# Eleven pairs instead of twelve in the early tile plan, and the last stage's first loads inside the tile loop

## The edit

The early plan covers 25 tiles of pairs 0 to 10 instead of 28 tiles of pairs 0 to 11. From the same formulas follow 15 open tiles mixed with the half ones, as before, and 7 closing full tiles instead of 4 (`CLOSED` is 49 instead of 52). The padding rows are written from tile 14 on instead of 17. The first two pieces of rows (pairs 0 to 3) are issued by SyncE inside the tile loop ahead of the load of tile 55. The rest of the eleven pairs follows the loop, and the first store comes after all row loads. ScalarE scales pair 0 inside its loop and pair 1 before the last tile's square root; pair 2 comes behind it. Rows of pairs live in other tiles of SBUF, so that the early ones don't lie on weights in use. One subtraction of the early plan stands earlier in VectorE's order. GpSimd's order and TensorE's order are as they were.

```diff
-PAD_AT = 17
+PAD_AT = 14
-PIECES = ((0, 1), (1, 1), (2, 2), (4, 2), (6, 2), (8, 2), (10, 2), (12, 1), (13, 1), (14, 2))
-STORES = ((0, 4), (4, 4), (8, 4), (12, 2), (14, 2))
+PIECES = ((0, 2), (2, 2), (4, 2), (6, 2), (8, 2), (10, 1), (11, 1), (12, 2), (14, 2))
+STORES = ((0, 4), (4, 4), (8, 2), (10, 2), (12, 2), (14, 2))
-EARLY, EARLY_PAIRS = 28, 12
+EARLY, EARLY_PAIRS = 25, 11
+ROWS_AT = 6
+WEIGHTED_AT = GRID - 1
+BACK_AT = CLOSED + 6
...
-        y1 = [group_of(stk32, 3072), group_of(vxf, 0), group_of(kqf, 0), group_of(stk32, 0)]
-        y2 = [group_of(stk32, 4608), group_of(vxf, 1536), group_of(hf, 0), group_of(stk32, 1536)]
+        y1 = [group_of(vxf, 0), group_of(kqf, 0), group_of(cxs[:, :, :].rearrange("p i c -> p (i c)"), 0), group_of(stk32, 0)]
+        y2 = [group_of(vxf, 1536), group_of(hf, 0), group_of(xns[:, 2:6, :, :].rearrange("p i t d -> p (i t d)"), 0), group_of(stk32, 1536)]
...
+                if g == BACK_AT:
+                    scattered_below(CLOSED)
+                    rows_back(0)
+                    rows_back(1)
                 load(g)
...
-            scattered_below(CLOSED)
-            for i in range(EARLY_PIECES):
+            for i in range(2, EARLY_PIECES):
                 rows_back(i)
-            store(0)
             scattered_below(GRID)
             for i in range(EARLY_PIECES, len(PIECES)):
                 rows_back(i)
-            for i in range(1, len(STORES)):
+            for i in range(len(STORES)):
                 store(i)
...
             for t in range(9, GRID):
                 step_b(t + 1, t)
-            weighted(0); step_b(-1, GRID); weighted(1); weighted(2); step_b(-1, GRID + 1)
-            for q in range(3, PAIRS):
+                if t >= WEIGHTED_AT:
+                    weighted(t - WEIGHTED_AT)
+            step_b(-1, GRID); weighted(GRID - WEIGHTED_AT); step_b(-1, GRID + 1)
+            for q in range(GRID - WEIGHTED_AT + 1, PAIRS):
                 weighted(q)
```

More of the change, by code:

```diff
@@ L73 @@
 CLOSED = GRID - TAIL
-assert OPEN + TAIL + EARLY == FULL and TAIL > 0 and EARLY_PAIRS % GROUP == 0
+assert OPEN + TAIL + EARLY == FULL and TAIL > 0
+ROWS_AT = 6
+WEIGHTED_AT = GRID - 1
+BACK_AT = CLOSED + 6
 def tile_order():
@@ L253, in early_fusion @@
         nm1 = ring("nm1_", 3, [P, TILES])
-        xn = ring("xn", 10, [P, TILES, D])
+        xns = sb("xns", [P, 10, TILES, D])
+        xn = [xns[:, i, :, :] for i in range(10)]
         xT = ring("xT", 2, [P, COLS])
@@ L266, in early_fusion @@
         pex = [[pexs[i][:, m, :, :] for m in range(MERGED)] for i in range(2)]
-        cx = [ring(f"cx{i}_", 2, [P, COLS]) for i in range(2)]
+        cxs = sb("cxs", [P, 4, COLS])
+        cx = [[cxs[:, 2 * g + i, :] for i in range(2)] for g in range(2)]
         rden = sb("rden", [P, TILES * HEADS])
@@ L364, in early_fusion @@
         xb = [room(4352, (2, D)), flat0[:, 4096:4096 + 2 * D].rearrange("p (c d) -> p c d", c=2)]
-        xs = [xn[(EARLY_PAIRS - 6 + i) % 10][:, :, :].rearrange("p t d -> p (t d)")[:, 0:2 * ROW].rearrange("p (c d) -> p c d", c=2) for i in range(6)]
+        xs = [xn[(ROWS_AT + i) % 10][:, :, :].rearrange("p t d -> p (t d)")[:, 0:2 * ROW].rearrange("p (c d) -> p c d", c=2) for i in range(6)]
         stat4 = sb("stat4", [P, 2, 6])
@@ L501, in load @@
                 if g < 6:
-                    after(sp, d_sum, EARLY_PAIRS - 6 + g)
+                    after(sp, d_sum, ROWS_AT + g)
                 after(sp, b_z, g - 6)
@@ L520, in load_weights, with scattered_below, rows_back @@
                              ).then_inc(ws_in[g % WEIGHTS], 16)
+            def scattered_below(stop):
+                for i in range(RESULTS):
+                    last = stop - 1 - (stop - 1 - i) % RESULTS
+                    sp.wait_ge(ye_out[i], 16 * blocks_to(last, chunks(last) - 1, RESULTS))
+            results = expert_d.rearrange("(w q p t) d -> w q p t d", w=2, p=P, t=GROUP * TILES)
+            def rows_back(i):
+                q, n = PIECES[i]
+                at = q % GROUP * TILES
+                for w, dst in enumerate((y1, y2)):
+                    sp.dma_start(dst[q // GROUP][:, at:at + n * TILES, :], results[w, q // GROUP, :, at:at + n * TILES, :]
+                                 ).then_inc(c_in[i], 16)
             load_weights(0)
@@ L544, in _ @@
                     pad(g - PAD_AT)
[L546 to L558, removed]
             def store(i):
@@ L1338, in slots, with count_early @@
                 dve.tensor_copy(slot[p % 6][:, :], slf[:, :]).then_inc(d_slot, 1)
+            def count_early():
+                after(dve, d_rank, EARLY_PAIRS - 1, 2)
+                dve.tensor_tensor(cnt12[:, :], base[EARLY_PAIRS % 2][:, :], ecap[:, :], ALU.subtract).then_inc(plan_step, 1)
             def plan_early():
-                after(dve, d_rank, EARLY_PAIRS - 1, 2)
                 n8 = ntl[:, 1, :]
-                dve.tensor_tensor(cnt12[:, :], base[EARLY_PAIRS % 2][:, :], ecap[:, :], ALU.subtract).then_inc(plan_step, 1)
                 dve.wait_ge(plan_step, 1)
@@ L1589, in _ @@
             reduce_max(15, 1); top_index(10); reduce_max(15, 2); stats2(12); moments2(12); reduce_max(15, 3); choices(10)
-            lead(10); onehot(10); weight_y(12); ranks(10); select(10); slots(10); reduce_max(15, 4); top8(11)
+            lead(10); onehot(10); weight_y(12); ranks(10); count_early(); select(10); slots(10); reduce_max(15, 4); top8(11)
             reduce_max(15, 5); stats3(12); top_index(11); choices(11); moments3(12); onehot(11); denom(13)
```

## What the kernel has to compute

```python
h = tokenise(x)                                  # 16x16 patches, two noisy linears, mish gate
h = concatenate([h, txt], axis=1)                # (32, 192, 128)
h = h + attention(layernorm(h))                  # 8 heads, residual, layer norm inside
xf = layernorm(h).reshape(-1, 128)               # 6144 tokens
gate_vals, idx = top_k(xf @ router_w, 2)
gates = softmax(gate_vals)
out = 0
for e in range(8):
    y = layernorm(xf + relu(xf @ w1[e] + b1[e]) @ w2[e] + b2[e]) * gamma[e] + beta[e]
    out = out + sum(where(idx == e, gates, 0)) * y
h = h + out
```

## Baseline

| what | before |
|---|---|
| time, median of 3 (lowest to highest) | 522.23 us (522.14 to 523.07) |
| the profiled execution's own time | 522.49 us |
| its span in the profile | 520.7 us |
| mean granted TensorE clock | 0.994 |
| TensorE busy | 477.7 us (92%) |
| VectorE / ScalarE / GpSimd busy | 419.1 / 363.0 / 307.1 us |
| indirect DMAs of GpSimd, rows of pairs (L1727) | 96, mean 996 ns |
| mean DMA rate | 174 GB/s |

### One profiled run, no edit

One profiled execution on the slowest core, in us unless ns is written; L12 is line 12 of the kernel. 1 busy time (PEld: TensorE's weight loads), 2 busy tenths in 40 slices (PEclk: granted clock), 3 DMA queues, 4 the chain that ended last, 5 costly groups with the idle time before them and its releaser, 6 DMA issues.

```text
span 520.7 us, 15481 instructions
## 1 busy us (share of the span) xinstructions
PE 477.7 (92%) x4636; PEld 377.0 (72%) x4636; DVE 419.1 (80%) x1711; ACT 363.0 (70%) x834; POOL 307.1 (59%) x447
## 2 busy tenths in 40 slices
PE   3779899999999999999989899999998999999975
PEld 3656556666666576667666799999998999999732
DVE  5887877999997898878755679899986888888765
ACT  5466557878776868675866587875776777877572
POOL 2352102534677887888787585777777775554520
PEclk9999999999999999999999999999999999999989
DMA  5255842413395242465213756787966988886598
GB/s 147 82 163 174 242 145 68 112 47 69 93 286 182 81 126 89 136 180 149 81 48 126 211 176 180 216 219 223 269 198 198 287 256 247 248 235 179 185 332 257
DMA packets 73396, 90.41 MB, mean 174 GB/s; under 512 B 9070, under 2 KB 57106, under 8 KB 73314
## 3 DMA queue, kind: packets, MB, share of 16 engines
q1 hardware_dynamic: 52466, 66.43, 45.1%
q0 software_dynamic: 6416, 12.93, 7.0%
q10 hardware_dynamic: 14432, 10.06, 6.3%
HBM read 63.25 MB, written 30.79 MB: 181 GB/s over the span
## 4 chain that ended last, share of the span: by engine, by line
PE 50%; POOL 16%; issue 14%; DVE 7%; DMA 5%; ACT 3%; SPq 3%; ACTq 1%; POOLq 0%; DVEq 0%
PE sbk L996 15%; POOL sorted_d L1727 9%; PE avb L1008 8%; PE mbk L1008 7%; DMA stk<-expert_d 3%; PE sbk L838 2%; PE mbk L871 2%; PE gen L819 2%; PE mbk L986 2%; DVE mx L1217 2%; PE sbk L898 2%; POOL rs L1713 1%; POOL kept L1704 1%; PE avb L913 1%; DMA xins<-in_xp 1%
## 5 line engine op out<-in xcount | busy, mean ns | idle before, releaser
L1727 POOL DMA_INDIRECT sorted_d<-pay,slot x96 | 95.6, 996 | 32.3 <-issue 26.1
L1217 DVE TENSOR_REDUCE mx<-mbk 128x4 f32<-128x768 f32 x96 | 91.2, 950 | 24.6 <-PE mbk L871 23.7
L659 ACT ACTIVATE pexs<-sbk 128x768 f32<-128x768 f32 x96 | 77.6, 809 | 28.2 <-PE sbk L898 26.4
L1741 POOL DMA_INDIRECT expert_d<-pexs,dest x70 | 69.9, 999 | 35.4 <-issue 17.0
L996 PE MATMUL sbk<-pexs 128*128 128x256 f32 (+1 forms) x224 | 50.5, 368 | 0.0
L707 ACT ACTIVATE pexs<-sbk,xins 128x256 f32<-128x256 f32 (+1 forms) x112 | 44.3, 462 | 8.8 <-PE sbk L996 5.4
L707 ACT ACTIVATE pexs<-sbk,w12s 128x256 f32<-128x256 f32 (+1 forms) x112 | 42.7, 450 | 9.9 <-PE sbk L996 9.1
L996 PE MATMUL sbk<-pexs,stk 128*128 128x256 f32 (+1 forms) x224 | 48.1, 358 | 0.5 <-issue 0.5
L1741 POOL DMA_INDIRECT expert_d<-xT,dest x33 | 33.0, 1001 | 17.5 <-DVE xT L1520 8.9
L996 PEld LDWEIGHTS sbk<-pexs 128*128 128x128 f32 x224 | 39.0, 190 | 3.9
L996 PEld LDWEIGHTS sbk<-pexs,stk 128*128 128x128 f32 x224 | 37.5, 191 | 4.3 <-issue 0.9
(11 more groups left out here) (278 smaller groups left out, 1254.5 us busy)
## 6 DMA issues: line engine op xcount, KB each, us to landing
stk<-pack_d SPq DMA_DIRECT2D x28, 512.0 KB
pexs<-pack_d SPq DMA_DIRECT2D x28, 512.0 KB, 4.8
stack_d<-kqs ACTq DMA_DIRECT2D x48, 192.0 KB
stk<-stack_d SPq DMA_DIRECT2D x64, 144.0 KB
xn<-sorted_d SPq DMA_DIRECT2D x47, 132.0 KB
pack_d<-in_w SPq DMA_DIRECT2D x16, 256.0 KB
xins<-in_xp SPq DMA_DIRECT2D x16, 128.0 KB, 3.4
hs<-in_txt SPq DMA_DIRECT2D x16, 128.0 KB, 2.6
```

Source lines behind the costliest of these rows:

```text
L659: act.activation(pex[p % 2][m][:, :, :], sbk[:, :, 0:COLS], ACT.Exp, scale=0.25).then_inc(a_pex, 1)
L1217: dve.tensor_reduce(dst, mbk[:, :, 0:COLS].rearrange("p h (c s) -> p h c s", c=2), AX.X, ALU.max).then_inc(d_mx, 1)
L1727: pool.indirect_dma_start(sorted_d[:, :], bass.IndirectOffsetOnAxis(ap=slot[p % 6][:, 2 * k + w:2 * k + w + 1], axis=0), pay[p % 6][:, k, ...
L1741: pool.indirect_dma_start(expert_d[:, :], bass.IndirectOffsetOnAxis(ap=dest[fin % DESTS][:, k:k + 1], axis=0), ye[fin % RESULTS][:, k, :], ...
```

## Forecast, written ahead of the run

The prediction took TensorE as the limit in the tile loop, with GpSimd's order fixing the last send. It summed 522.2 + 11.4 (wait) + 1.0 (clock) - 3.3 (end) = 531.3 us, predicting 531, range 526.5 to 534.5.

## On the chip

Slower: a run takes 2.3% more time than it did.

| | before | after |
|---|---|---|
| time, median of 6 runs each (lowest to highest) | 522.18 us (520.98 to 523.07) | 534.37 us (531.2 to 537.02) |
| ratio to before (95% interval) | 1 | 1.0231 (1.0187 to 1.0274) |
| span of the profiled execution | 520.7 us | 532.6 us |
| its mean granted clock | 0.994 | 0.982 |
| end of the last expert product (last L1008 before, last L1018 after) | 490.87 us | 504.28 us |

The changed kernel is 12.2 us slower. The page of the kernel after shows it before any row is read: busy times are nearly those of before, and in 40 slices there is one hole that all compute engines but GpSimd share, with the granted clock of TensorE low in the same place. Each digit is the busy share, or the clock, of a slice of 13.3 us in tenths.

The account below looks back on a forecast made before the run.

Parts of the forecast that it names:

- the main term: Tile loop, transpose of tile 25: its rows load only at about 394.5 us, putting 11.4 us more on the path.
- The smaller terms: Beside the 11.4 us at tile 25: 1.0 us lost to the clock and 3.3 us gained at the end.
- the loop would not start earlier: Start of the tile loop: gives nothing back, as TensorE comes from its last attention work, not the load of tile 0.
- The clock: TensorE idles nearly 13 us in one piece, so a lower granted clock may follow: 1 us, an estimate.
- the gain at the end: Last stage: earlier last scatter and row loads, with all stores queued behind them, give back 3.3 us and no more.
- The last scatter comes 1.6 us earlier: Last stage: without pair 2's 2.57 us wait ahead of the last square root, the last scatter comes some 1.6 us earlier.
- The last row loads can go about 2 us after the last scatter: Last stage: the last row loads, no longer behind the first store, go some 3.3 us earlier.
- The end follows the row loads: End of the kernel: all stores queue behind the last row loads, so their 3.3 us counts at the end.
- The way to the other side: Late sends come early enough for tile 25 at 384.5; only the end's gain stays, 519 us; chance of faster 0.05.

## Review

### Why the prediction was right, and where it missed

The forecast was a slowdown to 531 us, with 526.5 to 534.5 as the range. The kernel took 534.37 us, 0.13 us inside the upper edge: 12.2 us lost where 9.1 were forecast. The direction and the main term were right. The smaller terms all missed to the same side, so that the time still lay in the range is luck.

The main cause is the wait ahead of tile 25, and it was sized right. The early plan lets 25 instead of 28 tiles run before all token rows must be sent, but GpSimd's order, and with it the last send, stayed at about 392 us. TensorE, which reached tile 25 at 384.5 us in the kernel before, was ready for it at 385.6 us and waited 11.82 us for its rows. The forecast of 11.4 us more on the path is what the trace shows: the transpose moved by 12.92 us, and a wait of 1.50 us at tile 28 went away. That it fits to the tenth is luck: the last send was issued 0.91 us later than before and the load 0.63 us later, but the transpose followed the load after 2.31 us instead of 2.88. With the plan of 25 tiles alone, the end left as it was, the kernel took 534.3 us. With 25 tiles but the counts of all 12 pairs it took 534.4 us. With the changed kernel's ten late sends moved ahead of the scatters of tiles 13 to 17 it took 522.3 us, and the wait for the rows was gone.

That the loop would not start earlier held. The first transpose came 0.84 us earlier (290.10 against 290.94), but the second came 0.84 us later (295.48 against 294.64). Between them the first product took 3.58 us instead of 1.97, at a granted clock of 0.53 from 291.0 to 294.6 us, where it had been 1.00 before. Why the clock was low there was not tested.

The clock was put at 1 us as an estimate. It cost 1.5 us in the profiled run: the step after the wait took 5.23 us instead of 3.74, and the eight matmuls of its first product 3.13 us instead of 1.89. With the plan alone the same step took 1.3 us more still. The sign was right, the size low.

The step that failed is the gain at the end, forecast as 3.3 us. It was built on three sentences. The last scatter comes 1.6 us earlier: it did, to the tenth. The last row loads can go about 2 us after the last scatter, so 3.3 us earlier: in the changed kernel they went 4.3 us earlier, counted from the last product, with the first loads done by then and no store ahead of them. With only the order of scaling and stores changed they went only 0.7 us earlier, as the last scatter's rows landed late, with row loads in flight (that these hold it up is argued, not shown). The end follows the row loads: it did not. The profiled span gained 1.5 us there, and changing the order of the end alone gave 522.8 us against 522.25, no gain.

Nor can the new order claim these 1.5 us. With the plan of 25 tiles alone and the end's order left as it was, the time from the last product to the end of the span was 27.05 us in the profiled run, shorter than the 28.3 us of the changed kernel; before, it was 29.8 us. The plan itself moves the row loads: with its 7 closing full tiles instead of 4 they start 13.6 us before the end of the last product instead of 5.2. With 25 tiles and the counts of 12 pairs, which leave 4 closing tiles, they start 5.2 us before it, and the last stage takes 28.7 us. These are single profiled runs: the two with 4 closing tiles and the old order are 1.2 us apart, and the two with 7 closing tiles and the new order (28.3 us, and 27.4 us with the sends moved) 0.9 us. So the share of the plan isn't measured to the tenth, and whether the new order costs something is open; no run shows that it gains.

What sets the end in these traces is the DMA traffic. Windows of the kernel after show it (in the last two columns the busy share of the DMA engines and GB/s):

```profile
505.00:513.20 8.20, 5.80 (x18) 2.89 (x17) 7.08 (x27) 7.09 (x25) 5.38 (x6) 1.00 0.14 46
513.20:529.80 16.60, 10.54 (x30) 4.78 (x28) 10.82 (x38) 6.29 (x21) 0.00 (x0) 1.00 0.95 281
```

While the last scatters are awaited, the DMA engines are busy for 14% of the time. Then five pairs of rows (1.97 MB) and the whole output (3.15 MB) pass at 95% busy. This last stream of loads and stores takes 19.4 us, from 513.22 to the end at 532.6. Before, it began with the first store, 10.55 us after the last product, and took 19.3 us for four pairs and the output. In the changed kernel it begins 1.6 us earlier (8.94 us after the last product) and is no shorter, and so the end comes 1.5 us earlier. With the plan alone it began with the first store, 7.93 us after the last product, and took 19.1 us. No run changes the bytes of the stream alone, so this limit is read from the traces and not tested.

Not foreseen was a small cost of the loads put ahead of the load of tile 55: that load was issued at 489.36 us and took 5.63 us to land, and TensorE waited 0.51 us.

The way to the other side, sends that would come early enough for tile 25, did not occur in the changed kernel, but it is what moving the sends does. It was priced at 519 us and measured 522.3 us. Of the 3.3 us that it counted for the end 2.4 are there (27.4 us from the last product to the end, 29.8 before), and the scatters that are pushed back cost TensorE 2.6 us; the last product ends 2.1 us later than before.

The clock page of the Trainium skill, "TensorE: Matmul & The Clock Gate", section "What's actually happening", states that an idle TensorE falls back to 1.2 GHz, half of its 2.4 GHz. The trace agrees: behind the wait of 11.82 us the granted clock was 0.57 of full speed from 397.4 to 400.9 us, near the lower of the two levels. The Trainium skill, "DMA: Bandwidth & Descriptors", section "Issuing engines are not separate DMA queues", states that DMAs started by ScalarE, SyncE or GpSimd run on the same 16 DMA engines and interleave. The traces fit this and don't prove it: with the end's order alone changed, SyncE waited 7.2 us for GpSimd's scatters while row loads of its own queue were in flight.

### What to carry to other kernels

When a plan is made smaller so that a loop may start earlier, look first at what the loop waits for at its start, and then at what the smaller plan puts nearer. Here the start was not waiting, and the next barrier came three tiles sooner while what opens it, the last of a stream of indirect DMAs in program order, stayed in place; the loss was about three tiles. At the end of a kernel where everything is stored, moving the stores behind the last loads can leave the DMA engines idle ahead of these loads (14% busy here): count the bytes that are still to pass and when their stream begins, not when the last sum ends. And when a change has two parts, measure each alone: here the plan alone had a last stage as short as that of the changed kernel, and the new order that was meant to shorten it showed no gain.

### What the runs showed of the hardware that was not expected

How long TensorE stays at the lower clock after such a wait is not the same in every kernel. After waits of 11.82, 11.95 and 11.90 us the step took 5.23 us in the changed kernel, 5.33 us with 25 tiles and the counts of 12 pairs, and 6.57 us with the plan alone. In the last one, the windows are

```profile
396.40:400.00 3.60, 3.51 (x10) 2.89 (x11) 0.00 (x0) 1.22 (x3) 2.69 (x4) 0.50 0.90 273
400.00:404.00 4.00, 4.00 (x24) 3.83 (x23) 1.47 (x7) 1.82 (x5) 1.92 (x2) 0.72 1.04 391
```

with the granted clock as the third number from the end. The spread from run to run is no mark of the wait: with it the runs lay between 531.2 and 537.0 us in the changed kernel, 530.4 and 537.1 us with the plan alone, but 534.0 and 535.1 us with 25 tiles and the counts of 12 pairs; without it they lay between 519.9 and 527.9 us with the sends moved, 520.9 and 527.1 us with the end's order alone changed, and 519.4 and 524.7 us in the kernel before. The mean granted clock does not order them either: in the changed kernel the run of 531.2 us had 0.977 and one of 534.28 us had 0.982.
